# A third accumulating sum, more y buffers, and scatter rows from a diagonal sum in a routed-experts kernel

**Profile.** How to read it: one execution, slowest core, us unless ns; L and a number is a source line. 1 busy time by engine, 2 the same in 40 slices (tenths; PEclk the granted TensorE clock), 3 DMA queues, 4 the chain that set the end, 5 groups by cost and what they waited for, 6 DMA issues and landing times. The chain is left out here.

```text
span 605.9 us, 9442 instructions
## 1 busy us (share of the span) xinstructions
PE 517.2 (85%) x2332; PEld 360.8 (60%) x2332; DVE 355.8 (59%) x1055; ACT 202.9 (33%) x425; POOL 252.3 (42%) x191
## 2 busy tenths in 40 slices
PE   5999569999999699999898597789899899999910
PEld 1544248788886377778677464555455466676700
DVE  6799984565666978788599543333333344444403
ACT  0200036334333455555526033223333333333300
POOL 4377901000000000032231536678788876656670
PEclk9899979999999999999797599889999999999965
DMA  7321330143311000001530599967666767667747
GB/s 237 100 51 50 129 114 8 45 168 107 110 61 53 0 2 0 1 26 37 146 88 5 160 288 271 256 129 152 136 139 144 136 146 127 129 124 135 134 65 216
DMA packets 69495, 67.03 MB, mean 111 GB/s; under 512 B 6480, under 2 KB 64577, under 8 KB 69321
## 3 DMA queue, kind: packets, MB, share of 16 engines
q1 hardware_dynamic: 53705, 46.04, 25.9%
q0 software_dynamic: 13680, 17.44, 18.0%
q10 hardware_dynamic: 2064, 3.01, 1.5%
HBM read 51.47 MB, written 15.00 MB: 110 GB/s over the span
## 5 line engine op out<-in xcount | busy, mean ns | idle before, releaser
L534 POOL DMA_INDIRECT routed_sum<-mem,V_words x79 | 124.9, 1580 | 64.9 <-ACT mem L782 25.4
L1641 PE MATMUL psum<-mem 128*128 x316 | 115.3, 489 | 7.3 <-DVE mem L1093 6.7
L512 POOL TENSOR_TENSOR w_lo<-w_raw,w_hi 128x512 fp32r<-128x512 f32 (+1 forms) x13 | 13.9, 1088 | 184.3 <-ACT w_hi L624 158.1
L1641 PEld LDWEIGHTS psum<-mem 128*128 128x128 f32 x316 | 57.7, 196 | 43.3 <-issue 24.9
L1660 PE MATMUL psum<-mem,V_words 88*128 88x256 f32 x316 | 82.4, 383 | 0.8 <-issue 0.4
L526 POOL DMA_INDIRECT xh<-token_rows,V_words x48 | 52.0, 1083 | 28.1 <-issue 11.6
L1093 DVE COPY mem<-x_all 128x256 f32 x79 | 24.7, 313 | 58.4 <-PE psum L1641 29.9
L782 ACT ACTIVATE mem<-psum,weight 128x256 f32<-128x256 f32 x79 | 37.4, 473 | 62.3 <-PE psum L1660 58.3
L1660 PEld LDWEIGHTS psum<-mem,V_words 88*128 88x128 f32 x316 | 54.1, 191 | 6.1 <-issue 1.0
L1397 PE MATMUL psum<-xT_hi,w_hi 128*128 128x512 f32 x120 | 49.1, 409 | 4.4 <-DVE mem L1120 2.9
L775 ACT ACTIVATE V_words<-psum 128x176 f32<-128x176 f32 x79 | 25.0, 317 | 77.4 <-PE psum L1641 77.4
(11 more groups left out here) (206 smaller groups left out, 949.9 us busy)
## 6 DMA issues: line engine op xcount, KB each, us to landing
mem<-in_w_dram SPq DMA_DIRECT2D x79, 176.0 KB
mem<-in_w_dram SPq DMA_DIRECT2D x44, 256.0 KB, 5.4
w_raw<-in_w_dram SPq DMA_DIRECT2D x13, 384.0 KB, 3.0
mem<-comb_rows SPq DMA_DIRECT2D x8, 512.0 KB, 3.6
routed_sum<-zeros SPq DMA_DIRECT2D x2, 1152.0 KB
mem<-lag_rows_dram SPq DMA_DIRECT2D x16, 128.0 KB, 2.9
mem<-routed_sum SPq DMA_DIRECT2D x8, 256.0 KB, 4.5
routed_sum<-mem,V_words POOLq DMA_INDIRECT x79, 4.1
```

Of the source, the lines that this page charges most:

```text
L534: pool.indirect_dma_start(routed_sum[k], bass.IndirectOffsetOnAxis(ap=scatter_ids[:, j:j + 1], axis=0), ys[j % NY], None, bounds_check=T + ...
L1641: mm = pe.matmul(bank[GU_BANK[j % 2]][:, 0:2 * M1].rearrange("p (n m) -> p n m", n=2), xs[j % 2][:, c, :], wq_units[:, bass.ds(u + c * QE, ...
```

**Timings so far.**

| | before |
|---|---|
| median of 3 runs | 607.56 us (606.16 to 611.0) |
| profiled execution, time | 607.81 us |
| profiled execution, span | 605.9 us |
| PE busy | 517.2 us (85%) |
| DVE busy | 355.8 us (59%) |
| ACT busy | 202.9 us (33%) |
| POOL busy | 252.3 us (42%) |
| mean granted TensorE clock | 0.936 |
| scatters (L534) / gathers (L526) | 79 of mean 1580 ns / 48 of mean 1083 ns on POOL |
| scatter, issue to landing | 3.5 / 4.1 / 8.2 us (least, median, most) |
| gather, issue to landing | 2.8 / 3.7 / 7.0 us |

**Task.**

```python
x = x + tanh(g_xattn[0]) * L0_xattn(ctx, ctx, layernorm(x), ...)      # long convolution
x = x + tanh(g_ffn[0])   * L0_ffn(layernorm(x), ...)                  # 8 experts, top 2
x = x + tanh(g_xattn[1]) * L1_xattn(layernorm(x), ctx, ctx)           # 16-head causal attention
x = x + tanh(g_ffn[1])   * L1_ffn(layernorm(x), ...)

def L1_ffn(x, ...):            # E = 32, M = 176, H = 256, TOPK = 6
    scores = sigmoid(xf @ w_router)
    ...                        # 4 of 8 groups, then the 6 best of scores + corr_bias
    combine = zeros((T, E)).at[arange(T)[:, None], topk_idx].add(topk_w)
    g = einsum('th,ehm->etm', xf, gate_w)
    u = einsum('th,ehm->etm', xf, up_w)
    eo = einsum('etm,emh->eth', silu(g) * u, down_w)
    routed = einsum('te,eth->th', combine, eo)
    shared = silu(xf @ sh_gate_w) * (xf @ sh_up_w) @ sh_down_w
    return routed + shared
```

**Modification.** The sums become three and the y buffers eight. The scatter rows of the visits no longer come from a second set of one-hot matmuls; a table of the owner of each slot (one-hot over the 32 experts), held in reverse order of the tiles between zeros, is multiplied by the slot's token and summed along a diagonal, first for 16 visits, then for the rest, after the first two visits have begun. The same diagonal gives the weight of a visit, so that the visit table goes. The owner table is made before the rows of the shared expert are added. TensorE gets five filler matmuls after the slot matmul. tanh(g_ffn[1]) is multiplied into the combine weights, so the sums are only added. At the end each sum is loaded as soon as its last scatter has landed, in two transfers. The token table has no zero row any more.

```diff
-NXG, NW, NY, NACC = 7, 3, 6, 2
+NXG, NW, NY, NACC = 7, 3, 8, 3
+SPAN = NV + E1 - 1
+FIRST_VISITS = 16
...
@@ sync
-            sp.wait_ge(rows_ready, 1)
-            sp.wait_ge(hot_ready, 1)
+            sp.wait_ge(slots_ready, 1)
+            sp.wait_ge(scatter_ready, 2)
             load_quarter(1)
...
             for k in range(NACC):
-                sp.wait_ge(added[k], tiles_added(k, NV - 1 - (NV - 1 - k) % NACC))
-            for q in range(B // 2):
-                for k in range(NACC):
-                    sp.dma_start(acc_in[k][:, 2 * q:2 * q + 2, :],
-                                 routed_sum[k][2 * q * S:(2 * q + 2) * S].rearrange("(b s) d -> s b d", b=2)).then_inc(acc_loaded[q], 16)
+                k = (NV + k) % NACC
+                sp.wait_ge(added[k], visits_added(k, NV))
+                for h in range(2):
+                    sp.dma_start(sums_in[k][:, 4 * h:4 * h + 4, :],
+                                 routed_sum[k][4 * h * S:(4 * h + 4) * S].rearrange("(b s) d -> s b d", b=4)).then_inc(sums_loaded[k], 16)
             for q in range(B // 2):
-                sp.wait_ge(x_new, 12 + 2 * q + 2)
+                sp.wait_ge(x_new, 12 + 8 + q + 1)
@@ gpsimd
             def scatter(j):
-                k = j % NACC
+                c, k = NV - 1 - j, j % NACC
                 pool.wait_ge(ys_ready, j + 1)
                 if j >= NACC:
-                    pool.wait_ge(added[k], tiles_added(k, j - NACC))
+                    pool.wait_ge(added[k], visits_added(k, j))
...
             pool.memset(zeros[:], 0.0).then_inc(pool_const, 1)
+            pool.memset(slot_hot, 0.0).then_inc(pool_const, 1)
...
-            pool.iota(visit_rows, pattern=[[1, NV], [0, E1]], base=0, channel_multiplier=0,
+            pool.iota(spare_rows, pattern=[[0, NV + 1]], base=T + 1, channel_multiplier=1,
                       allow_small_or_imprecise_dtypes=True).then_inc(pool_steps, 1)
+            pool.memset(owned_row, 0.0).then_inc(pool_steps, 1)
...
-            pool.wait_ge(scatter_ready, 1)
             for j in range(NV):
                 if j + NXG < NTILE:
                     gather(j + NXG)
+                if j == 0:
+                    pool.wait_ge(scatter_ready, 1)
+                elif j == FIRST_VISITS:
+                    pool.wait_ge(scatter_ready, 2)
                 scatter(j)
@@ scalar
-            for g in range(GROUPS_B):
-                token_hot(g, hotV, tokV, hotV_ready, tokV_ready)
@@ vector
-                dve.tensor_tensor(comb, rt[1], sel, ALU.mult).then_inc(q["comb_ready"], 1)
+                dve.scalar_tensor_tensor(out=comb, in0=rt[1], scalar=tgates[:, 3:4], in1=sel, op0=ALU.mult, op1=ALU.mult).then_inc(q["comb_ready"], 1)
...
-                link(dve.tensor_tensor(visit_bf, tile_bf, expert_bf, ALU.add))
-                for g in range(GROUPS_B):
-                    some = slice(g * PG, (g + 1) * PG)
-                    dve.tensor_tensor(hotV[g], visit_steps, visit_bf[:, some].unsqueeze(1).broadcast_to([P, NV, PG]),
-                                      ALU.is_equal).then_inc(hotV_ready, 1)
...
             def owners():
+                chain.add(dve.memset(after_slot[:, :, 0:1], 1.0))
+                link(dve.tensor_tensor(after_slot[:, :, 1:E1 + 1], over(slot_pos[:], E1), slots_to[:].unsqueeze(1).broadcast_to([P, NTILE, E1]),
+                                       ALU.is_ge))
+                dve.tensor_tensor(slot_hot[:, E1 - 1:NV, :], after_slot[:, :, 0:E1], after_slot[:, :, 1:E1 + 1], ALU.subtract).then_inc(owners_ready, 1)
...
+            def owned_rows():
+                dve.wait_ge(tokens_read, 1)
+                link(dve.tensor_tensor(owned_row[:, E1 - 1:NV, :], slot_hot[:, E1 - 1:NV, :], over(slot_row, E1), ALU.mult))
+
+            def visit_rows(v0, v1):
+                c0, c1 = NV - v1, NV - v0
+                diagonal = owned_row[:, c0:c1, 0:1].rearrange("p c o -> p (c o)")
+                diagonal = bass.AP(diagonal.tensor, diagonal.offset, [*diagonal.ap, [E1 + 1, E1]])
+                link(dve.tensor_reduce(visit_row[:, c0:c1], diagonal, AX.X, ALU.add))
+                link(dve.scalar_tensor_tensor(out=spare_ids[:, c0:c1], in0=visit_row[:, c0:c1], scalar=0.0, in1=spare_rows[:, c0:c1],
+                                              op0=ALU.is_equal, op1=ALU.mult))
+                dve.scalar_tensor_tensor(out=scatter_ids[:, c0:c1], in0=visit_row[:, c0:c1], scalar=-1.0, in1=spare_ids[:, c0:c1],
                                          op0=ALU.add, op1=ALU.add).then_inc(scatter_ready, 1)
...
             gather_tokens()
+            slot_rows()
+            owners()
             for p in range(B // 2):
                 add_pair(p, L[1]["yT_ready"], 3, 8, ROWS_BANK[p])
-            scatter_tokens()
-            owners()
-
             for j in range(AHEAD):
                 tile_weight(j)
             dve.wait_ge(expert_ready, 3)
             visit_x(0)
             visit_x(1)
+            owned_rows()
             visit_hidden(0)
             for j in range(NV + 1):
...
+                if j == 0:
+                    visit_rows(0, FIRST_VISITS)
+                elif j == 1:
+                    visit_rows(FIRST_VISITS, NV)
-            for p in range(B // 2):
-                rows = X[:, 2 * p:2 * p + 2, :].rearrange("p b d -> p (b d)")
-                dve.wait_ge(acc_loaded[p], 16 * NACC)
-                for k in range(NACC):
-                    dve.wait_ge(x_new, 8 + p + 1 if k == 0 else 12 + NACC * p + k)
-                    dve.scalar_tensor_tensor(out=rows, in0=acc_in[k][:, 2 * p:2 * p + 2, :].rearrange("p b d -> p (b d)"),
-                                             scalar=tgates[:, 3:4], in1=rows, op0=ALU.mult, op1=ALU.add).then_inc(x_new, 1)
+            for n in range(NACC):
+                k = (NV + n) % NACC
+                dve.wait_ge(sums_loaded[k], 32)
+                for p in range(B // 2):
+                    rows = X[:, 2 * p:2 * p + 2, :].rearrange("p b d -> p (b d)")
+                    dve.wait_ge(x_new, 8 + 4 * n + p + 1)
+                    dve.tensor_tensor(rows, rows, sums_in[k][:, 2 * p:2 * p + 2, :].rearrange("p b d -> p (b d)"), ALU.add).then_inc(x_new, 1)
@@ tensor
-            ids_by(0, NTILE, tokW, tokW_ready).then_inc(slots_ready, 1)
-            pe.wait_ge(L[1]["h_done"], turn(2, 0))
-            ids_by(1, NV, tokV, tokV_ready).then_inc(rows_ready, 1)
...
+            mm.then_inc(slots_ready, 1)
+            keep_clock(5, 3, w_raw[:, 0, 0:HALF])
...
             pe.wait_ge(L[1]["h_done"], turn(2, 1))
-            pe.wait_ge(gather_ready, 1)
-            pe.wait_ge(scatter_ready, 1)
             pe.wait_ge(expert_ready, 3)
             for j in range(AHEAD):
                 tile_T(j)
+            pe.wait_ge(tokens_read, 1)
             visit_gate_up(0)
```

More of the change, by code:

```diff
@@ L114, in build @@
         token_id = sb("token_id", [P, B])
-        own = sb("own", [P, 2])
+        own = sb("own", [P, 1])
         unit_steps = sb("unit_steps", [P, E1])
@@ L198, in build @@
         rank_steps = carve(mem, place, SLOTS, PG, dt=BF16)
-        hotW, tokW, hotV, tokV = [], [], [], []
+        hotW, tokW = [], []
         for _ in range(GROUPS_B):
@@ L203, in build @@
             tokW.append(carve(mem, same, NTILE, PG, dt=F16))
[L204 to L209, removed]
+        tile_steps = carve(mem, place, NTILE, PG, dt=BF16)
         after_slot = carve(mem, place, NTILE, E1 + 1, dt=BF16)
+        spare_rows = carve(mem, place, NV + 1)
+        owned_row = carve(mem, place, SPAN, E1)
         assert place[0] <= KBD_WORDS, place
         place = [0]
-        acc_in = [carve(mem, place, B, D) for _ in range(NACC)]
+        sums_in = [carve(mem, place, B, D) for _ in range(NACC)]
+        assert place[0] <= QUARTERS * quarter
         place = [KBD_WORDS + router_words - KT * T]
@@ L223, in build @@
         place = [KBD_WORDS + router_top]
-        visit_hot = carve(mem, place, NV, E1, dt=BF16)
+        slot_hot = carve(mem, place, SPAN, E1, dt=BF16)
         assert place[0] <= KBD_WORDS + ARENA
-        place = [QUARTERS * quarter]
-        slot_hot = carve(mem, place, NTILE, E1, dt=BF16)
-        assert place[0] <= KBD_WORDS + router_words - KT * T
         place = [0]
@@ L236, in build @@
         hs = [carve(V_words, place, M1) for _ in range(2)]
-        pair_code, pair_tile, pair_rank, pair_expert = (carve(V_words, place, PAIRS, dt=U32) for _ in range(4))
-        tile_bf, rank_bf, expert_bf, visit_bf = (carve(V_words, place, PAIRS, dt=BF16) for _ in range(4))
+        pair_code, pair_tile, pair_rank = (carve(V_words, place, PAIRS, dt=U32) for _ in range(3))
+        tile_bf, rank_bf = (carve(V_words, place, PAIRS, dt=BF16) for _ in range(2))
         gather_ids = carve(V_words, place, NTILE, dt=U32)
         scatter_ids = carve(V_words, place, NV, dt=U32)
-        spare_ids = carve(V_words, place, NV)
+        spare_ids, visit_row = (carve(V_words, place, NV) for _ in range(2))
+        slot_row = carve(V_words, place, NTILE)
```

(126 more changed lines are left out.)

5 lines of the change are left out of this document (removed).

**After the run.** Change in run time: -0.73%.

| | before | after |
|---|---|---|
| median of 11 runs | 610.48 us | 604.16 us |
| ratio, 95% interval | | 0.9927 [0.9898, 0.9956] |
| profiled execution, span | 605.9 us | 603.4 us |
| PE busy / POOL busy | 517.2 / 252.3 us | 510.7 / 255.3 us |
| scatter, issue to landing (least, median, most) | 3.5 / 4.1 / 8.2 us | 3.8 / 4.3 / 7.8 us |

The change makes the kernel 0.7% faster, about 4.5 us (0.0073 of 610), where 22 us were forecast, and the time lies outside the range. The ratio is taken from the fast runs alone and not from the two medians.

What follows compares the result with a forecast made beforehand. Four limits in turn were taken to bound the routed experts: start, saturated weight transfers, GpSimd's gathers and scatters, and the tail. 8 + 3 + 9 + 2 = 22 us of 607.6 gave 586 us, range 576 to 597.

Steps and rivals of the forecast that it cites:

- The start wins 11 us, of which 8 stay: Start of the routed experts: first gate-up 8 to 9 us earlier, about 2 us of clock; 8 of 11 us counted.
- The fillers return 2 us of clock: Before the first visit's products: five filler matmuls on TensorE were to return about 2 us of clock.
- A third sum saves nothing while the transfers are saturated: From 345 to 390 us the weight quarters must still pass, starting no earlier, so a third sum saves nothing.
- GpSimd's pace between 390 and 495 us stays: Until about 495 us GpSimd sets the pace, some 3.1 us for a gather and a scatter; nothing changes.
- The rival: Three scatters in flight lengthen gather landings; 41 rounds grow by 0.7 us, 29 us, giving 615 us; slower had chance 0.03.
- The backlog of scatters at the end goes, 9 us: Tail: with three sums the last scatter lands about 5 us after the last product, 9 us less.
- The 3 us of stalled y copies: Tail: the backlog of six scatters stalls the y copies by about 3 us, counted as won with three sums.
- Early loads of the sums save 2 us: End of the kernel: loading finished sums early saves about 2 us more; four extra adds are mostly hidden.

**Why the forecast of 22 us was wrong.**

The main cause: the change puts the load of the second quarter of the gate and up weights behind new work, the second diagonal sum of VectorE (3.76 us), so that it starts at 353.1 us instead of 343.7, and the down weights of visit 3, which are loaded for each visit, stand behind 13 transfers of these quarters on SyncE's queue. TensorE waits 10.0 us for them. With this one wait moved behind the quarter's load, the same kernel took 596.43 us, 0.9782 of the time before, instead of 0.9927; that is 1.45% or some 9 us. With the quarter as late as in the change, but the down weights of visits 3 and 4 issued ahead of it, it took 598.84 us (0.9814): so the place in the queue alone costs more than half of it. The rest was not taken apart. Even with the wait moved the change gives some 13 us and not 22; what is missing then is mainly the 8 us of the earlier start.

Step by step, as the prediction put them:

- *The start wins 11 us, of which 8 stay.* This failed. The first products came 5.8 us earlier (339.9 against 345.7), not 8 to 9: once VectorE's tables were out of the way they waited for the gathers, the third of which came at 338.1. Visit 0 had its y copy (the scaled result of a visit, which the scatter sends on) 6.4 us earlier. By visit 3 that was a loss of 10.8 us. The prediction had the weight quarters "start no earlier", which was right, but took them as starting at the same time, and the diff shows otherwise: the wait in front of them now names the second diagonal sum. The prediction put that sum, deferred until two visits have begun, at nothing. Its 3.76 us cost TensorE one wait of 3.3 us, and the load that waits for its end cost the 10.0 us.
- *The fillers return 2 us of clock.* They did not: eight matmuls took 4.70 us, against 5.06. Windows of the kernel after (from and to in us, length, busy us and instructions of TensorE, its weight loads, VectorE, ScalarE and GpSimd; last, granted clock, 1.00 being 2.4 GHz, DMA share and GB/s):

```profile
334.00:336.00 2.00, 0.36 (x2) 0.20 (x2) 1.80 (x5) 0.00 (x0) 1.39 (x3) 1.00 0.69 222
336.00:338.00 2.00, 0.69 (x3) 0.24 (x2) 0.20 (x2) 0.56 (x2) 1.70 (x2) 0.81 0.61 181
338.00:340.00 2.00, 0.83 (x3) 0.44 (x3) 0.81 (x4) 0.56 (x2) 1.39 (x3) 0.50 0.38 110
340.00:342.00 2.00, 2.00 (x4) 1.24 (x5) 1.92 (x2) 0.00 (x0) 1.70 (x2) 0.50 0.45 120
```

  The granted clock was still at 2.4 GHz in the window after the fillers, which ended at 333.8, and at 1.2 GHz when the products began; TensorE had been busy for 1.88 of the 6 us from 334 to 340, waiting for the gathers.
- *A third sum saves nothing while the transfers are saturated.* Also wrong, the other way. With the third sum and the eight y buffers as the only change, the scatters were 4.5 us earlier at scatter 9, at 270 to 275 GB/s against 268 to 279 before (360 to 390 us). GpSimd issues gathers and scatters in one order, so a scatter that waits for its sum also holds back the next gather: before, four scatters of this stretch waited 1.6 to 2.5 us for their sum, with three sums none.
- *GpSimd's pace between 390 and 495 us stays.* Right: 13 issues and 16.34 us in 20, against 16.33. The rival, by which three scatters in flight make each of 41 rounds 0.7 us longer, did not come about: from scatter 9 to scatter 40 it took 102.8 us before and after. The pace is why what is lost or won before this stretch is kept: the 3.1 us of delay at scatter 9 are 3.1 us at scatter 40.
- *The backlog of scatters at the end goes, 9 us.* Right in kind, near in size: the last scatter started 9.5 us after the last y copy before, 1.6 after. The 3 us of stalled y copies on top of it did not appear: from visit 41 to the last the y copies took 87.3 us before and 87.6 after, and 85.9 with the third sum and the y buffers alone.
- *Early loads of the sums save 2 us.* The sign was wrong. From the start of the last scatter to the end of the span it took 17.0 us before and 19.0 after. There is one MB more to load, and four more adds. With the third sum alone and the sums loaded after the last scatter it took 21.0 us, and 18.7 with early loads and the quarter's load set free. So the new tail (early loads, in half as many transfers, and plain adds) does save some 2 us, but of a tail that the third sum makes 4 us longer; and the last scatter, with the early loads beside it, took 7.78 us to land instead of 3.83. The backlog and the early loads together were to save 11 us behind the last y copy; from it to the end of the span it took 26.5 us before and 20.6 after, which is 5.9.

The sum as measured, in the profiled spans: the third sum and the y buffers alone give 9.5 us (605.9 to 596.4; by the ratio of the runs, 0.9796, some 12 us); the rest of the change with the wait put right gives 2.7 us more (593.7), of which 2.3 are the tail; the misplaced wait takes 9.7 back (603.4). Of the 9.5 us, 5.8 are won before the last y copy (579.4 to 573.6) and 3.7 behind it; the forecast had 12 us for the third sum (3 + 9), all of them from the backlog at the end, so that its size comes near the measured one is luck. By the ratios, 0.9796 and 0.9782, whose intervals overlap, that rest can't be told from nothing. So the rework ahead of the visits is worth next to nothing even with this wait put right: its gain of 4.1 us at visit 0 (349.4 against 353.5) is gone by visit 3 (364.3 against 362.1). Between them TensorE waits 3.4 us for VectorE's second diagonal sum, and its mean granted clock from 350 to 360 us is 0.76, where it is 0.97 with the third sum and the y buffers alone. Whether a later or cheaper sum would keep the gain was not tried.

The Trainium skill bears on both mechanisms. The Trainium skill's page "DMA: Bandwidth & Descriptors", section "Two DMAs through the same engine are not ordered", says that descriptors in one queue of one DMA engine start in order, and its section "Queues, rings and completion order" that an engine goes round between its queues. The traces fit the first: down weights issued behind the 13 parts came into use 5.8 us after their issue (364.6 to 370.5), and issued ahead of them they were no longer waited for; no run here tests the second. The Trainium skill's page "VectorE: DVE Perf Modes", section "The perf-mode tier table", gives a reduction only the basic rate and lists 2293 ns for an operation with two operands on 2048 float32 elements at that rate. The multiplication that feeds the diagonal sum agrees, with 1.75 us for 1536 elements (1.1 ns each); the sum itself took 3.76 us for 2016 elements (1.9 ns each). The Trainium skill's page "SBUF — State Buffer", section "Door 1", says that each access that goes on to another 16-byte line pays a penalty, and the diagonal steps by 33 float32, 132 bytes; no run here sums the same elements without the step.

**What to carry to other kernels.**

When a change replaces what a wait names, look at what is issued behind that wait on the same queue, not at the engine that does the new work: here 3.76 us of VectorE's time became 10 us of TensorE's, through a small transfer (176 KB) that stood behind 13 transfers of 256 KB. A transfer that the next step needs belongs ahead of a bulk load whose first use is far off (the second quarter is first used by visit 8). And an advance that is won ahead of a stage of fixed pace is worth only what is left of it when that stage begins.

**What was not expected of the hardware.**

A third scatter in flight did not slow the gathers where the transfers were saturated: between 355 and 392 us the median gather landed 6.3 us after its issue with the third sum and the y buffers alone, and 6.6 us before, and the stretch from scatter 3 to scatter 9 took 22.9 us against 25.4. The last scatter's landing of 3.83 us doubled to 7.78 when the other two sums, 1 MB each, were loaded while it was under way. And TensorE's long wait was paid twice: after the 10.0 us the four matmuls of the down product that had waited took 2.04 us, and 1.03 us one visit later, with the mean granted clock at 0.66 from 360 to 375 us instead of 1.00.
